# A graph layer on one core: 28 gathered tiles on TensorE instead of 16, narrower window one-hots, fewer q loads and a ring that shrinks once

**Profile.** How to read it: one execution, slowest core, us unless ns; L and a number is a source line. 1 busy time by engine, 2 the same in 40 slices (tenths; PEclk the granted TensorE clock), 3 DMA queues, 4 the chain that set the end, 5 groups by cost and what they waited for, 6 DMA issues and landing times.

```text
span 989.9 us, 21860 instructions
## 1 busy us (share of the span) xinstructions
PE 773.9 (78%) x4750; PEld 622.5 (63%) x4822; DVE 662.5 (67%) x1590; ACT 380.2 (38%) x648; POOL 717.1 (72%) x762
## 2 busy tenths in 40 slices
PE   1744695666438888888878888989999899899998
PEld 1714472222138777777777777777777778777784
DVE  7667868788835555555577775666767766766665
ACT  2743597666413333333344443222222222222230
POOL 6777777777777777777777777777777777777730
PEclk9856798556559999999999999999999999999999
DMA  9476523333543333333444433333333323332313
GB/s 294 119 269 179 132 72 75 81 80 80 131 104 74 72 73 73 76 73 72 91 102 92 100 72 83 66 64 77 64 66 75 67 64 76 64 66 64 67 42 98
DMA packets 102661, 91.31 MB, mean 92 GB/s; under 512 B 73637, under 2 KB 78389, under 8 KB 102408
## 3 DMA queue, kind: packets, MB, share of 16 engines
q1 hardware_dynamic: 76144, 51.04, 19.6%
q0 software_dynamic: 24256, 37.31, 17.6%
q10 hardware_dynamic: 2136, 1.62, 0.6%
HBM read 72.00 MB, written 14.54 MB: 87 GB/s over the span
## 4 chain that ended last, share of the span: by engine, by line
SPq 29%; PE 29%; issue 13%; DVE 11%; ACTq 7%; ACT 5%; DMA 4%; DVEq 1%
SPq L596 15%; PE pd L989 9%; PE pb L1001 7%; ACTq L823 5%; PE pc L978 4%; DVE ring L1332 4%; SPq L538 4%; SPq L589 4%; PE pc L876 3%; SPq L524 2%; ACTq L413 2%; SPq L580 2%; DMA big_a<-zeros 2%; PE pa L918 1%; DMA xs<-x_stack 1%
## 5 line engine op out<-in xcount | busy, mean ns | idle before, releaser
L642 POOL DMA_INDIRECT ring<-p_table,src_idx x710 | 671.2, 945 | 216.5 <-issue 194.9
L989 PE MATMUL pd<-hm 128*97 128x193 f32 x1564 | 292.8, 329 | 0.0
L978 PEld LDWEIGHTS pc<-w3q,r_sb 128*128 128x128 f32 x1564 | 201.4, 194 | 101.8 <-issue 50.2
L978 PE MATMUL pc<-w3q,r_sb 128*128 128x96 f32 x1564 | 210.1, 278 | 64.5 <-issue 30.7
L989 PEld LDWEIGHTS pd<-hm 128*97 128x97 f32 x1564 | 246.0, 166 | 3.4
L799 ACT ACTIVATE r_sb<-pa 128x512 f32<-128x512 f32 x196 | 116.7, 596 | 274.2 <-issue 173.3
L1285 DVE TENSOR_TENSOR gram<-gram,pd 97x97 f32<-97x97 f32 x196 | 50.2, 256 | 174.6 <-PE pd L989 166.6
L809 ACT ACTIVATE hm<-pc 128x384 f32<-128x384 f32 x196 | 96.1, 490 | 181.6 <-DVE pc L1279 173.2
L1182 DVE BATCH_NORM_STATS2 edge_st<-r_sb 96x512 f32 (+1 forms) x196 | 121.5, 675 | 35.6 <-ACT r_sb L761 34.2
L1279 DVE TENSOR_TENSOR pc<-pc,ring 128x384 f32<-128x384 f32 x194 | 108.4, 559 | 43.2 <-PE pc L978 42.8
L1001 PE MATMUL pb<-ring 128*128 128x288 bf16 x784 | 112.4, 287 | 21.7 <-DVE ring L1332 21.7
(11 more groups left out here) (125 smaller groups left out, 477.9 us busy)
## 6 DMA issues: line engine op xcount, KB each, us to landing
w3q<-q_table SPq DMA_DIRECT2D x782, 11.2 KB
ring<-p_table,src_idx POOLq DMA_INDIRECT x710
ln_buf<-p_table ACTq DMA_DIRECT2D x704, 0.4 KB
xs<-x_stack SPq DMA_DIRECT2D x98, 72.0 KB
x_stack<-ring SPq DMA_DIRECT2D x6, 980.0 KB, 5.6
xs<-x_stack SPq DMA_DIRECT2D x98, 60.0 KB
ln_buf<-p_table SPq DMA_DIRECT2D x320, 0.4 KB
ring<-in_x_nodes SPq DMA_DIRECT2D x5, 480.0 KB, 10.8
```

The lines of the kernel that those rows point to most:

```text
L642: nc.gpsimd.indirect_dma_start(out=ring[:, tile * C:(tile + 1) * C], out_offset=None, in_=table, in_offset=bass.IndirectOffsetOnAxis(ap=id ...
L978: last = nc.tensor.matmul(pc[:, j % 2, t * C:(t + 1) * C], r_sb[:, j % 2, t * TILE:(t + 1) * TILE], w3q[:, j, t, :], start=True, stop=True)
L989: last = nc.tensor.matmul(pd[0:M1, j % 2, 0:HW], hm[:, j, t, WIN:HW], hm[:, j, t, :], start=(t == 0), stop=(t == n - 1))
```

**Old kernel.**

| | before |
|---|---|
| time, median of 3 | 986.55 us |
| span of the profiled execution | 989.9 us |
| TensorE matmul, weight load busy | 773.9 us (78%), 622.5 us (63%) |
| VectorE busy | 662.5 us (67%) |
| ScalarE busy | 380.2 us (38%) |
| GpSimd busy | 717.1 us (72%) |
| GpSimd gathers from `p_table` (L642) | 710 x 945 ns, 194.9 us of idle between them put to issue |
| q loads (L596) | 782, each 11.2 KB |
| one-hot pieces (L1332) | 112, mean 1080 ns |
| near matmuls (L1001) | 784, 112.4 us |
| window sum (L989), 193 columns | 1564 records, 292.8 us |
| share of the chain that ended last | SyncE's queue 29% (L596 15%), TensorE 29%, issue 13%, VectorE 11%, ScalarE's queue 7% |

**Reference program.**

```python
def _mlp(h, W, b, gamma, beta):
    h = relu(h @ W + b)
    return gamma * (h - mean(h, axis=0)) * rsqrt(var(h, axis=0) + EPS) + beta

h = relu(layernorm(x))
node_feat = _mlp(h, W_node, ...)                       # 6250 x 96
edge_feat = _mlp(edge_attr, W_edge, ...)               # 100000 x 96, from 4 attributes
row, col = edge_index                                  # col is sorted
message = concatenate([h[row], h[col], edge_feat], axis=1)
message = _mlp(message, W_msg, ...)                    # 100000 x 96
out = x + segment_sum(message, col, 6250) + node_feat
```

**Change tried.** The window one-hot and the window sum are 32 to 80 columns wide, by the group's place (`WINS`), instead of 96. The q rows are loaded once per group up to group 84, twice up to group 152, and once per tile behind it. TensorE gathers seven groups, 28 tiles, placed 13 or 14 groups apart (105, 119, 132, 146, 159, 173, 187), and its pieces run from group 90 to group 184: tile t begins at group 90 + 95 t / 28, so it has three groups (3, 2 and 2 pieces) or four (2, 2, 2 and 1). A finished tile is summed in the step in which the next one begins. The table is split into parts from group 65 on, a part every 2 groups instead of every 3 from 67. The ring goes from 60 places to 32 once. Two near groups are buffered instead of four.

```diff
@@ -27,6 +27,8 @@
 LAST_ROWS = LAST_EDGES - (LAST_TILES - 1) * TILE
 EP = NG * GROUP
 WIN = 96
+Q_WHOLE, Q_HALF = 84, 152
+WINS = ((84, 32), (128, 48), (156, 56), (176, 64), (NG, 80))
 NB = -(-(N + WIN) // P)
 NP = NB * P
 NQ = -(-NB // 4)
@@ -48,8 +50,8 @@
 LOOPS = NG // BODY
 RAW = 12
 RING = 60
-MID, LATE = 37, 29
-STAGES = 3
+LATE = 32
+STAGES = 5
 AHEAD = 3
 IDX_W = NTILES
 LN_CHUNK = 10
@@ -82,18 +84,36 @@
 
 
 NN = -(-N // P)
-NEAR = tuple(range(FAR[0] - 4, FAR[0]))
-NEAR_T = len(NEAR) * TPG
-PART_AT, PART_GAP, PART_B = 67, 3, 5
+NEAR_G = 7
+NEAR_T = NEAR_G * TPG
+NEAR_AT, NEAR_SPAN = 90, 95
+PART_AT, PART_GAP, PART_B = 65, 2, 5
 PARTS = -(-NN // PART_B)
 HOT_B = 7
 HOTS = NN // HOT_B
 HOT_BUFS = 4
-NEAR_AT, NEAR_GAP = 106, 5
-HOT_TURNS = (2, 2, 2, 1, 0)
-
-
+
+NEAR_BUFS = 2
+
+
+def near_from(tile):
+    return NEAR_AT + tile * NEAR_SPAN // NEAR_T
+
+
+NEAR = tuple(near_from((k + 1) * TPG) + 2 for k in range(NEAR_G))
 W_GATHER, W_SCALES, W_DIAG = (8, 4), 9, 2
+
+
+def q_per_group(g):
+    return 1 if g < Q_WHOLE else TPG // 2 if g < Q_HALF else TPG
+
+
+def q_first_tiles():
+    return [g * TPG + k * (TPG // q_per_group(g)) for g in range(NG) for k in range(q_per_group(g))]
+
+
+def tile_firsts():
+    return [t - t % (TPG // q_per_group(t // TPG)) for t in range(NTILES)]
 
 
 def graph_layer(nc, x_rows, x_nodes, x_t, src_cols, src_near, dst_cols, dst_rows, row_bases, tile_bases, edge_rows, packed, w_edge,
...
@@ -326,6 +348,18 @@
         def tiles(i, j):
             return LAST_TILES if isinstance(i, int) and num(i, j) == NG - 1 else TPG
 
+        def window(g):
+
+            return next(w for end, w in WINS if g < end)
+
+        def q_windows(g):
+
+            return min(q_per_group(g), tiles(0, g))
+
+        def q_loads(g):
+
+            return sum(q_windows(h) for h in range(g % BODY, g, BODY))
+
         def passes(eng, body):
 
             body(0)
@@ -352,11 +386,11 @@
 
         def slot(g):
 
-            return g if g < RING else g - RING if g < RING + MID else (g - RING - MID) % LATE
+            return g if g < RING else (g - RING) % LATE
 
         def slot_freed(g):
 
-            return g + 1 - (RING if g < RING + MID else MID if g < RING + MID + LATE else LATE)
+            return g + 1 - (RING if g < RING + LATE else LATE)
 
         def pool_groups():
 
@@ -382,16 +416,23 @@
 
         def near_turns(g):
 
-            tile, turn = divmod(g - NEAR_AT, NEAR_GAP)
-            if not 0 <= tile < NEAR_T:
-                return []
-            first = tile * HOTS + sum(HOT_TURNS[:turn])
-            return list(range(first, first + HOT_TURNS[turn]))
-
-        def near_tile(g, turn):
-
-            tile, at_turn = divmod(g - NEAR_AT, NEAR_GAP)
-            return [tile] if 0 <= tile < NEAR_T and at_turn == turn % NEAR_GAP else []
+            for tile in range(NEAR_T):
+                at, end = near_from(tile), near_from(tile + 1)
+                if at <= g < end:
+                    return [tile * HOTS + h for h in range(HOTS) if h * (end - at) // HOTS == g - at]
+            return []
+
+        def near_starts(g):
+
+            return [tile for tile in range(NEAR_T) if near_from(tile) == g]
+
+        def near_ends(g):
+
+            return [tile for tile in range(NEAR_T) if near_from(tile + 1) == g]
+
+        def near_row(tile):
+
+            return near[:, tile % (NEAR_BUFS * TPG) * C:(tile % (NEAR_BUFS * TPG) + 1) * C]
 
         def hot_at(n):
...
@@ -586,15 +627,17 @@
                     i, j = at(0, g)
                     if g % 2 == 0:
                         load_edges(g // 2 + 2)
+                        first = NG + sum(q_per_group(h) for h in range(g))
                         _, at_node = nc.values_load_multi_w_load_instructions(
-                            bases[0:1, NG + g * TPG:NG + (g + 2) * TPG], [mybir.EngineType.SP], min_val=0,
-                            max_val=N - 1,
+                            bases[0:1, first:first + q_per_group(g) + q_per_group(g + 1)], [mybir.EngineType.SP],
+                            min_val=0, max_val=N - 1,
                             skip_runtime_bounds_check_because="a node of an edge, below N by the kind of input")
 
                     wait(sp, pre_summed, g - 3)
-                    for t in range(tiles(0, g)):
-                        sp.dma_start(w3q[M1:M1 + TWIN, j, t, :],
-                                     q_table[bass.ds(at_node[g % 2 * TPG + t], TWIN), :]).then_inc(q_in[j], 16)
+                    for k in range(q_windows(g)):
+                        sp.dma_start(w3q[M1:M1 + TWIN, j, k, :],
+                                     q_table[bass.ds(at_node[g % 2 * q_per_group(g) + k], TWIN), :]).then_inc(
+                                         q_in[j], 16)
                     for n in far_part(g, FAR_P1, (P - FAR_BY_ACT) * FAR_T, 0):
                         load_far(n)
                     for c in part_step(g, -2):
@@ -603,11 +646,10 @@
                         rows = p_table[c * PART_B * P:min((c + 1) * PART_B, NN) * P, :]
                         sp.dma_start(stage(c), rows.rearrange("(b p) c -> p b c", p=P)).then_inc(
                             stage_in[c], 16)
-                    for tile in near_tile(g + 3, 0):
+                    for tile in near_starts(g + 3):
                         if tile % TPG == 0:
                             k = tile // TPG
-                            sp.wait_ge(low_made, PARTS)
-                            sp.wait_ge(pre_added, RING + MID)
+                            sp.wait_ge(pre_added, RING)
                             wait(sp, near_hot, (k - 1) * TPG * HOTS)
                             sp.dma_start(near_src[:, k % 2, :], src_near[k:k + 1, :].to_broadcast([P, GROUP])).then_inc(
                                 near_src_in[k % 2], 16)
...
@@ -972,11 +1014,11 @@
                         return
                     g, n = num(i, j), tiles(i, j)
                     pe.wait_ge(edge_relu, g + 1)
-                    pe.wait_ge(q_in[j], i * (16 * TPG) + 16 * n)
+                    pe.wait_ge(q_in[j], 16 * (q_loads(g) + q_windows(g)))
                     wait(pe, msg_relu, g - 1)
                     for t in range(n):
                         last = nc.tensor.matmul(pc[:, j % 2, t * C:(t + 1) * C], r_sb[:, j % 2, t * TILE:(t + 1) * TILE],
-                                                w3q[:, j, t, :], start=True, stop=True)
+                                                w3q[:, j, t * q_per_group(g) // TPG, :], start=True, stop=True)
                     last.then_inc(pre_summed, 1)
 
                 def window_sum(i, j):
...
@@ -986,7 +1028,8 @@
                     wait(pe, win_added, g - 1)
                     pe.wait_ge(hot_built, g + 1)
                     for t in range(n):
-                        last = nc.tensor.matmul(pd[0:M1, j % 2, 0:HW], hm[:, j, t, WIN:HW], hm[:, j, t, :],
+                        last = nc.tensor.matmul(pd[0:M1, j % 2, WIN - window(g):HW], hm[:, j, t, WIN:HW],
+                                                hm[:, j, t, WIN - window(g):HW],
                                                 start=(t == 0), stop=(t == n - 1))
                     last.then_inc(win_summed, 1)
 
...
@@ -1255,9 +1298,10 @@
                     g, n = num(i, j), tiles(i, j)
 
                     wait(dve, win_summed, g - 3)
-                    V.tensor_tensor(hm[:, j, 0:n, 0:WIN],
-                                    dst_at[:, g * TPG:g * TPG + n].unsqueeze(2).to_broadcast([P, n, WIN]),
-                                    window_ramp.unsqueeze(1).to_broadcast([P, n, WIN]),
+                    w = window(g)
+                    V.tensor_tensor(hm[:, j, 0:n, WIN - w:WIN],
+                                    dst_at[:, g * TPG:g * TPG + n].unsqueeze(2).to_broadcast([P, n, w]),
+                                    window_ramp[:, 0:w].unsqueeze(1).to_broadcast([P, n, w]),
                                     ALU.is_equal).then_inc(hot_built, 1)
 
                 def add_gathered(i, j):
...
@@ -1268,8 +1312,9 @@
                     g, n = num(i, j), tiles(i, j) * C
                     dve.wait_ge(pre_summed, g + 1)
                     if g in NEAR:
-                        dve.wait_ge(near_made, (g - NEAR[0] + 1) * TPG)
-                        rows = near[:, (g - NEAR[0]) * (TPG * C):(g - NEAR[0] + 1) * (TPG * C)]
+                        k = NEAR.index(g)
+                        dve.wait_ge(near_made, (k + 1) * TPG)
+                        rows = near[:, k % NEAR_BUFS * (TPG * C):(k % NEAR_BUFS + 1) * (TPG * C)]
                     elif g in FAR:
                         dve.wait_ge(far_in[g - FAR[0]], 16 * P * TPG)
                         rows = far[:, (g - FAR[0]) * (TPG * C):(g - FAR[0] + 1) * (TPG * C)]
...
@@ -1287,7 +1332,8 @@
                         dve.wait_ge(gram_added, NG)
                         message_scales()
                     wait(dve, win_added, g)
```

(45 more changed lines are left out.)

**Effect.** The kernel now needs 6.4% more time.

The changed kernel takes 1050.86 us (median of 4 runs, 1047.32 to 1055.18), the kernel before 986.66 us beside it: 1.064 times as long, 95% interval 1.0619 to 1.0661. The profiled execution has a span of 1045.5 us; it is one of the two shorter runs (1047.3 and 1047.4 us, against 1054.4 and 1055.2 us).

A forecast was written before the change was run, and what follows sets the result against it. The group period in the lockstep of TensorE, VectorE and the load queue was to set the end. 58 us gained and 114 us lost made net 56 us lost, less about 5 us: 1037 us, 8 in 10 between 1005 and 1056 us.

The forecast's parts named there:

- The main cause: Groups 90 to 185: the finished tile's sum behind the next tile's first pieces holds TensorE up, 59 us.
- The sign and the size: Whole kernel: slower by over 0.2%, chance 0.87; 1037 us, 8 in 10 between 1005 and 1056 us.
- The early gain: Groups before 90: one q load and a narrower window start group 90 near 503 us instead of 561 us, 58 us gained.
- The gathering part: Groups 90 to 185: twelve more tiles, 84 more pieces, make 494 us against 380 us before, 114 us lost.
- The last groups: At the end: narrower windows and an eased q queue give back about 5 us.
- the three terms: 58 us gained before group 90, 114 us lost in groups 90 to 185, about 5 us back at the end.
- The other side: If the sum does not hold TensorE up, 59 us fall away: about 970 us, GpSimd setting the end.

**Why the prediction was right.**

**The main cause, foreseen.** The prediction said that VectorE sums a finished tile only behind the first two or three pieces of the next one, that TensorE may not start that tile before the sum, and that this costs 59 us. Shown: with the sum moved ahead of those pieces and nothing else changed, the kernel took 981.9 us instead of 1050.9 us, 69.0 us less; and with the sum moved behind them in the kernel before, that one took 1008 to 1030 us in four runs instead of 987.6 us. In the profile it is one row: the products of the pieces waited 93.3 us, and a sum ended 66.8 us of it. The order of two operations on VectorE, not the amount of added work, made the change a loss.

**The sign and the size.** 1037 us was forecast, between 1005 and 1056; 1050.9 us was measured, 64.2 us above the kernel before where 50 were forecast.

**The early gain: right step, too small.** One q load per group and a narrower window were to bring the first 65 groups to 2.2 us each and group 90 to 503 us, 58 us earlier. Measured: 2.06 us (389 records of 8 per group in 100 us), group 90 near 490 us, 70 us earlier. The 2.8 us while the table is split came out as said. The prediction took TensorE's 2.39 us less 0.2 us; the window sum of 129 columns takes 0.88 us instead of 1.31 us, and 0.33 us came off each group.

**The gathering part: the missed term.** It was put at 494 us for groups 90 to 185. From the window sum of group 90 (493.0 us) to that of group 185 (1001.9 us) it took 508.8 us. A group with two pieces was 4.48 us, at the end 4.7 us, where 4.5 us had been said. The first group of a tile with three pieces was put at 8.1 us; it took 7.6 us where the clock stayed full and 9.06 us or more where it fell. The prediction treated TensorE's wait as a wait and nothing else. After standing still for 2.84 us its granted clock was 0.50, 1.2 GHz, and 21 products took 4.16 us; behind a wait of 2.83 us that left the clock full, at 561.6 us, they took 2.73 us. The clock fell in this way at 15 of the 27 stops of the profiled run. With useless products in the wait the granted clock stayed at 1.00 and the kernel took 1022.5 us: the clock is 28.4 us of the loss, and the wait itself, the 40.6 us between 1022.5 and 981.9 us, is less than the 59 us forecast. The Trainium skill, in "TensorE: Matmul & The Clock Gate" (the section "HAM oscillation — how this bites in real kernels"), describes a matmul kernel in which every burst of matmuls begins cold behind a wait, and pays the transition each time. The trace agrees in part: the loss comes back from tile to tile, with 0.94 to 0.95 granted over each 100 us from 500 to 900 us, but not at every stop.

**The last groups: almost no gain.** About 5 us were to come back behind group 185, where windows are narrower and the queue of q loads was thought to have eased. The time from the last tile's sum to the end was 45.4 us before (944.5 to 989.9 us) and 44.2 us after (1001.3 to 1045.5 us). The q rows are loaded once per tile there in both kernels, and the window is 80 columns instead of 96. The chain of waits shows two groups in a row, first before, then after:

```profile
951.31 1.31 PE pd L989 x8
...
953.71 1.31 PE pd L989 x8
```

```profile
1008.17 1.21 PE pd L1031 x8
...
1010.46 1.20 PE pd L1031 x8
```

The window sum is 0.1 us shorter, and so is the group, 2.29 us instead of 2.40 us. TensorE's products and window sums are 64 or 65% of the chain there in both kernels (944 to 972 us and 1001 to 1028 us), ScalarE's loads for the two `FAR` groups about 15%.

**Why the total came so near: in part luck.** By the profiled runs (989.9 us before, 1045.5 us after), the early part gained 71 us (window sum of group 90 at 493.0 instead of 564.0 us) where 58 were said, the gathering part lost 128 us (508.8 instead of 381.0 us) where 114 were said, and the end gave back 1 us instead of 5. That is a net loss of 55.6 us against the 51 us that the three terms gave, because the first miss hides most of the other two. In the gathering part two misses cancel as well: the 494 us were 435 us of work and 59 us of waiting; the work was 444.6 us (the kernel with the sum ahead), the waiting 40.8 us (485.4 us with the useless products) and the clock 23.4 us. The 380 us that the prediction set against them count 96 groups and not 95, a slip of 4 us. And 1050.9 us lies near the upper end of the range, 1056 us.

**The other side: half right.** If the sum did not hold TensorE up, the time was to be 970 us, with GpSimd setting the end. With the sum moved ahead it was 981.9 us, and GpSimd did not set it: its last gather started at 936.3 us, and VectorE's waits show none for gathered rows from 500 us on. The lockstep of VectorE's pieces and TensorE's products did, at 4.48 us a group with two pieces. That also says why 28 tiles pay so little even in the right order: fewer loads and narrow windows alone, with 16 tiles, gave 984.7 us, since GpSimd's 710 gathers then end at 950 us and VectorE waits 75.8 us for them between 700 and 960 us. Twelve tiles fewer on GpSimd bring its end to 937 us, but their 84 pieces use up nearly all of the 71 us that were gained early: with the sum ahead, groups 90 to 185 take 444.6 us, where the kernel before took 381.0 us.

**What to carry to other kernels.**

Where a producer engine works ahead for the next item, put the operation that frees the consumer's accumulator ahead of that work: here the 0.45 us sum behind 2.1 or 3.1 us of pieces cost 69 us over 27 stops, although its place adds no work to either engine. Look in the page's groups for the releaser of the idle time: a short operation that ends long waits, as the sum does here, may be out of place and not too slow. And price a recurring stop of TensorE with the clock that it loses: 28.4 us of those 69 went with the clock.

**What the runs showed of the hardware that I had not expected.**

Short stops are enough to halve TensorE's clock, but not always. After 2.84 us of idle time the granted clock was 0.50 for about 3 us. Stops of nearly the same length go either way: at 543.5 us, behind 2.83 us of idle time, the clock was at half, and at 561.6 us, behind 2.83 us too, it was full. The same 21 products then took (chain of waits):

```profile
543.54 4.25 PE pb L1044 x21
...
561.64 2.73 PE pb L1044 x21
```

In the kernel before with the late sum it was 0.50 behind an idle time of only 1.21 us at 699 us (the products ahead of that had themselves waited 0.69 us). Yet in the changed kernel the first such stop left the clock full, between 505 and 507 us with no product in it, here with the start of the next products:

```profile
505.00:507.00 2.00, 0.00 (x0) 0.00 (x0) 2.00 (x4) 0.00 (x0) 1.39 (x3) 1.00 0.18 40
507.00:510.00 3.00, 2.94 (x24) 2.47 (x25) 0.65 (x2) 0.49 (x1) 2.39 (x3) 1.00 0.21 47
```

The same program can take quite different times: the kernel before with the late sum took 1008.0 us in one run and 1027 to 1030 us in three, at a mean granted clock of 0.911 and 0.889 to 0.895. Whether the stops of the first run left the clock full is not shown, as it has no rows. The two levels, half and full, agree with what the Trainium skill lists in "TensorE: Matmul & The Clock Gate" ("What's actually happening").
